# First layer of a two-layer decoder: the next element's norm placed between the MLP's thirds, and its transposes ahead of the last two chunk products

## The chip, the core and the metric

The kernel runs on one core of one Trainium2 chip. Five engines work on their own instruction queues, each in program order, and wait for each other through semaphores: TensorE (PE) does matrix products and transposes into PSUM, VectorE (DVE) and ScalarE (ACT) do elementwise work and read PSUM, GpSimd (POOL) does small work in SBUF, and SyncE (SP) issues DMAs. The metric is the time of one execution in microseconds on the device.

## What is computed

A decoder with two layers of attention, cross attention and feed-forward, each behind a residual and a layer norm, on x of shape 8 x 512 x 256. Only the first sublayer is touched by the change. For each of the 8 batch elements it is, cut from the reference:

```python
x = _layernorm(x + _L0_attn_ref(x, ...), axis=-1)
# _L0_attn_ref, gated linear attention with its own MLP, in short:
xn = layernorm(x, ln1_w, ln1_b)
q, k, v, g = xn @ Wq, xn @ Wk, xn @ Wv, xn @ Wg
gk = log_sigmoid((xn @ Wgk1) @ Wgk2 + bgk2) / 16
h = h * exp(gk_t) + k_t v_t;  o_t = q_t h        # scan over 512 tokens, 4 heads
x1 = x + (rmsnorm(o) * rms_w * silu(g)) @ Wo
y = x1 + square(leaky_relu(layernorm(x1, ln2_w, ln2_b) @ W1 + b1)) @ W2 + b2
```

## The kernel before

`gla_layer` takes the eight elements one after the other, two in flight. An element has 512 tokens as four chunks of 128. All buffers (`x`, `xn`, `xT`, `res`, the work area) exist twice and go by the element's parity, so elements b and b + 2 share them.

One function, `order()`, yields steps (name, element, part), and each engine walks through the same list and issues its own part of each step. So the list sets the order on every engine. In one turn of its loop, c is the element whose attention is computed and b = c - 1 the one that is finished behind it; a step's name is what the engines do for it:

- `first`: the first norm of an element's rows. Part 0 takes the moments on VectorE (lines 189, 193, 203) and the reciprocal root on GpSimd (lines 220, 222); part 1 scales the rows into `xn` on VectorE (line 212).
- `xT`: TensorE turns `xn` (line 148, eight transposes), ScalarE copies it into `xT` (line 248), and VectorE, under the same name, prepares the residual with the second bias added (line 551, the tile `res`), which from element 2 on waits for the store of element c - 2.
- `low`, `q`, `g`, `k`, `v`: projections on TensorE. `square`, `normed`, `onT`, `attn`: the chunk outputs of element b are squared and copied by ScalarE (lines 507, 508), summed on VectorE (622), raised to the power -1/2 on GpSimd (686, 689), scaled on VectorE (626), turned on TensorE (148), gated on VectorE (631) and projected on TensorE (165).
- `second`, `xT2`, `mlp`, `leaky`, `out`: the second norm and the MLP of element b. The hidden layer comes in thirds: ScalarE adds the bias (514, 515), VectorE does the leaky step (647), ScalarE squares (520); `out` on TensorE waits for all three squares.
- `sums`, `exps`, `decayed`: gate sums on VectorE, the exponentials on ScalarE (500 to 503), the decayed keys and queries on VectorE (581 to 594).
- `kdT`, `scores`, `dh`, `o`: the chunk stretch. `scores` i (399) and `o` i (411, 414) are the products of chunk i, with a masked copy of the scores on VectorE (617) between them.
- `last`: the residual and the sublayer's closing layer norm; part 2 scales on VectorE (212) and the store follows.

PSUM has a ring of three banks for all of these ("short") and one bank for `o`; a step that claims a bank waits until the one three claims earlier has been emptied.

Of the kernel before, what the change touches and what calls it, by code (L numbers as in the profile page):

```python
# [252 lines left out]
def gla_layer(nc, A, K, psum, x_in, x_out, weights, SLOTS):  # L253
# [4 lines left out]
    with ExitStack() as ctx:  # L258
# [36 lines left out]
        def order():  # L295
            yield "first", 0, 0
            yield "first", 0, 1
            for b in range(-1, B):
                c = b + 1
                yield "square", b, 0  # L300
                yield "xT", c, 0
                yield "normed", b, 0
                yield "low", c, 0
                yield "q", c, 0
                yield "onT", b, 0
                yield "attn", b, 0
                yield "second", b, 0
                yield "z", c, 0
                yield "soft", c, 0
                yield "second", b, 1  # L310
                yield "g", c, 0
                yield "xT2", b, 0
                yield "k", c, 0
                yield "mlp", b, 0
                yield "sums", c, 0
                yield "leaky", b, 0
                yield "mlp", b, 1
                yield "leaky", b, 1
                yield "mlp", b, 2
                yield "leaky", b, 2  # L320
                yield "exps", c, 0
                yield "decayed", c, 0
                yield "v", c, 0
                yield "out", b, 0
                yield "kdT", c, 0
                yield "last", b, 0
                yield "scores", c, 0
                yield "dh", c, 0
                yield "last", b, 1
                yield "dh", c, 1  # L330
                yield "dh", c, 2
                yield "o", c, 0
                yield "scores", c, 1
                yield "scores", c, 2
                yield "first", c + 1, 0
                yield "o", c, 1
                yield "scores", c, 3
                yield "first", c + 1, 1
                yield "o", c, 2
                yield "o", c, 3  # L340
                yield "last", b, 2

        work = [(what, b, i) for what, b, i in order() if 0 <= b < B]

        with nc.Block() as block:
# [177 lines left out]
            def _(dve):  # L523
# [11 lines left out]
                for what, b, i in work:  # L535
# [3 lines left out]
                        norms["first"].moments(dve, nth, Z["x"])  # L539
                    elif what == "first":  # L540
                        norms["first"].apply(dve, Z["x"], Z["xn"]).then_inc(st.sem("xn1"), 1)
                    elif what == "xT":
                        if b == 0:
                            dve.wait_ge(*K["first_consts_in"])
                            dve.wait_ge(K["made"], 9)
# [2350 lines left out]
```

## Time and profile before

| what | us |
|---|---|
| median of 3 runs | 2825.54 |
| lowest and highest run | 2804.14 and 2825.64 |
| the profiled execution | 2827.11 |
| span of its trace | 2825.4 |
| TensorE busy (share of the span) | 2369.9 (84%) |
| VectorE busy | 1719.1 (61%) |
| ScalarE busy | 1332.5 (47%) |
| GpSimd busy | 367.0 (13%) |

The span reaches from the first to the last instruction in the trace; the profiled execution's own time is 1.7 us longer. The shares are of the whole program of six sublayers; the first one has its own limits, which the rows below show. Line numbers are those of the kernel before.

### The profile page before, as it was taken

Reading aid. Unit: us, or ns where it says so; the run is one execution under the profiler, and the core shown is the slowest. Engines: PE = TensorE matmul, PEld = TensorE weight load, DVE = VectorE, ACT = ScalarE, POOL = GpSimd, SP = SyncE. Lnnn points to the kernel's source line nnn. Section 1 sums busy time; section 2 is a strip of 40 time slices with the busy share of each in tenths; the row PEclk is TensorE's granted clock in tenths of the full one; section 3 lists DMA queues with packets and bytes.
Section 4 is the critical chain, followed back from the end, with each engine's and each line's share of the span. In section 5 each row is a group of like instructions: output and inputs, shape, how many; then the busy total and the mean of one; then the engine's idle time right before and its main releaser. Section 6 shows DMA issues by size and latency. Waiting matters only on the chain. (4 is left out here: it accounts for less than half of the span.)

```text
span 2825.4 us, 32039 instructions
## 1 busy us (share of the span) xinstructions
PE 2369.9 (84%) x11624; PEld 1505.7 (53%) x11624; DVE 1719.1 (61%) x3508; ACT 1332.5 (47%) x1928; POOL 367.0 (13%) x331
## 2 busy tenths in 40 slices
PE   6989898875888888887999789998468888776998
PEld 4666666653333333334566456565355555554886
DVE  5665656643666656663643589898587767852232
ACT  2333333311555545563222566565177887782221
POOL 0000010000000000000056500000112222111000
PEclk7898989966999989999999899998789999998999
DMA  2000000005333333314034511111200000002000
GB/s 77 8 15 15 16 16 15 8 8 153 61 61 66 60 60 61 60 31 162 5 65 66 94 56 69 46 68 45 95 15 31 31 31 30 23 16 75 15 23 23
DMA packets 104948, 132.46 MB, mean 47 GB/s; under 512 B 21748, under 2 KB 87556, under 8 KB 104792
## 3 DMA queue, kind: packets, MB, share of 16 engines
q1 hardware_dynamic: 90440, 115.58, 15.1%
q0 software_dynamic: 11904, 14.69, 3.2%
q8 instruction: 94, 1.54, 0.2%
q10 hardware_dynamic: 2448, 0.14, 0.1%
q14 instruction: 62, 0.51, 0.1%
HBM read 73.69 MB, written 31.20 MB: 37 GB/s over the span
## 5 line engine op out<-in xcount | busy, mean ns | idle before, releaser
L987 DVE TENSOR_REDUCE xattn_tops<-region 128x2 f32<-128x1024 f32 x256 | 306.3, 1220 | 124.8 <-PE region L771 124.7
L924 ACT ACTIVATE xattn_probs<-region 128x1024 f32<-128x1024 f32 x256 | 256.2, 1022 | 125.8 <-PE region L760 124.7
L156 PE MATMUL region<-gla_xT,weights_even 128*128 128x512 f32 (+1 forms) x416 | 202.1, 641 | 19.9 <-ACT gla_xT L248 19.9
L760 PE MATMUL region<-xattn_qs,xattn_ks 49*128 49x512 f32 x512 | 125.7, 493 | 62.2 <-DVE xattn_tops L987 31.4
L156 PE MATMUL region<-mamba_xT,weights_odd 128*128 128x512 f32 x320 | 155.8, 634 | 3.1 <-DVE mamba_xh L1988 3.1
L2489 DVE CUSTOM_DVE_ANT_0 weights_even<-psi_wedge,region,psi_unsign 128x512 f32<-128x512 f32 x128 | 95.4, 746 | 101.2 <-ACT psi_wedge L2323 100.0
L156 PEld LDWEIGHTS region<-gla_xT,weights_even 128*128 128x128 f32 (+1 forms) x416 | 78.0, 194 | 133.4 <-issue 107.7
L789 PE MATMUL region<-xattn_probs,xattn_va 128*32 128x512 f32 x1024 | 142.5, 624 | 1.1 <-ACT xattn_o_T L951 1.1
L771 PE MATMUL region<-xattn_ks,xattn_qs 48*128 48x512 f32 x512 | 124.6, 485 | 13.5 <-DMA xattn_ks<-xattn_khi 9.2
L165 PE MATMUL region<-weights_even,gla_work 128*128 128x256 f32 x512 | 119.7, 394 | 17.6 <-DVE gla_work L631 11.0
L760 PEld LDWEIGHTS region<-xattn_qs,xattn_ks 49*128 49x128 f32 x512 | 48.5, 188 | 140.5 <-DVE xattn_tops L987 71.1
L771 PEld LDWEIGHTS region<-xattn_ks,xattn_qs 48*128 48x128 f32 x512 | 51.5, 197 | 131.9 <-issue 78.7
L1202 PE MATMUL region<-moe_xT,weights_even 128*128 128x512 f32 x256 | 119.4, 611 | 0.0
L165 PEld LDWEIGHTS region<-weights_even,gla_work 128*128 128x128 f32 x512 | 99.4, 197 | 37.1 <-DVE gla_work L631 13.1
L507 ACT ACTIVATE gla_work<-region 128x1024 f32<-128x1024 f32 x8 | 8.2, 1025 | 216.2 <-PE region L414 216.2
L2320 ACT ACTIVATE psi_wedge<-region 128x512 f32<-128x512 f32 x128 | 75.1, 587 | 70.4 <-PE region L2188 51.0
L2323 ACT ACTIVATE psi_wedge<-psi_wedge,psi_g_eps,psi_g_sq 128x512 f32<-128x512 f32 x128 | 104.2, 814 | 4.1
L156 PEld LDWEIGHTS region<-mamba_xT,weights_odd 128*128 128x128 f32 x320 | 63.3, 204 | 77.5 <-issue 73.5
L2665 ACT ACTIVATE ffn_silu<-region 128x512 f32<-128x512 f32 x48 | 28.5, 594 | 159.8 <-PE region L2622 159.8
L2186 PE MATMUL region<-psi_fA 128*128 128x512 f32 x128 | 63.1, 493 | 40.5 <-DVE psi_low L2489 23.9
L2197 PE MATMUL region<-ident,weights_even 128*128 128x128 f32 x512 | 70.3, 290 | 26.5 <-ACT weights_even L2328 26.5
L2328 ACT ACTIVATE weights_even<-weights_even,psi_low 128x512 f32<-128x512 f32 x128 | 90.4, 710 | 0.1
(537 smaller groups left out, 5423.4 us busy)
## 6 DMA issues: line engine op xcount, KB each, us to landing
weights_even<-mamba_cs SPq DMA_DIRECT2D x32, 512.0 KB, 4.7
xattn_qs<-xattn_qhi SPq DMA_DIRECT2D x128, 64.0 KB, 2.3
xattn_ks<-xattn_khi SPq DMA_DIRECT2D x128, 64.0 KB, 2.3
moe_sums<-moe_picked SPq DMA_DIRECT2D x9, 512.0 KB, 8.4
gla_x<-in_x SPq DMA_DIRECT2D x8, 512.0 KB, 3.9
x_after_gla<-gla_res SPq DMA_DIRECT2D x8, 512.0 KB, 2.9
xattn_x<-x_after_gla SPq DMA_DIRECT2D x8, 512.0 KB, 4.1
xattn_ctxT<-in_ctxT SPq DMA_DIRECT2D x8, 512.0 KB, 4.5
```

The lines of the kernel that those rows point to most:

```text
L156: last = st.nc.tensor.matmul(o[0:m, i, :], w[:, c, col + i * P:col + i * P + m], rhs[:, c, :], start=c == 0, stop=c == kc - 1)
L165: last = st.nc.tensor.matmul(o[:, t * D:t * D + D], lhs[:, base + c, t * P:t * P + P], w[:, base + c, :], start=c == 0, stop=c == kc - 1)
L760: last = mm(o[:, r, :], ks[rows, ring(n), a, j * P:j * P + P], qs[rows, ring(n), a, :], start=True, stop=True)
L771: last = mm(o[:, r, :], qs[rows, ring(n), a, t * P:t * P + P], ks[rows, ring(n), a, :], start=True, stop=True)
L789: last = mm(o[32 * g:32 * g + 32, :], vas[b % 2][:, j, 2 * qd + r + 8 * a, :], probs[:, p % 3, a, r, :], start=j == 0, stop=j == NT - 1)
L924: A_(probs[:, p % 3, a, :, :], st.region(f"k{v}")[:], ACT.Exp).then_inc(st.emptying(f"k{v}"), 1)
L987: V.tensor_reduce(tops[:, n % 2, t, a::2], st.region(f"q{u}")[:], AX, ALU.max).then_inc(st.emptying(f"q{u}"), 1)
L1202: last = mm(o[:, a, :], w[:, c, (NE + i) * P:(NE + i) * P + P], xT[:, b, c, :], start=c == 0, stop=c == DC - 1)
L2320: A_(wedge[:, i % 2, :], st.region(f"s{b}_{i}")[:, 0, :], ACT.Relu).then_inc(st.sem("wedge_in"), 1)
L2323: A_(wedge[:, i % 2, :], wedge[:, i % 2, :], ACT.Sqrt, scale=g_sq[:], bias=g_eps[:]).then_inc(st.sem("wedge_root"), 1)
L2328: last = A_(scores[:, k, :], scores[:, k, :], ACT.Exp, scale=-1.0, bias=low[:, b % 2, k:k + 1], accum_out=sums[:, b % 2, k:k + 1])
L2489: V.tensor_tensor_reduce(scores[:, j, :], wedge[:, j % 2, :], st.region(f"s{b}_{j}")[:, 1, :], unsign[:], 1e30, ALU.add, ALU.min, low[:, b ...
```

## The change

Three things move in the list, and one step gets a second name. The two parts of `first` for element c + 1 stand behind the first `leaky` of the MLP instead of in the chunk stretch. `xT` of element c + 1 stands between the last `scores` and the last two `o` of element c, instead of behind the next `square`. What VectorE did under the name `xT` stays where it was, under the new name `biased`. For element 0, `xT` is yielded ahead of the loop.

```diff
--- before.py
+++ after.py
@@ -295,10 +295,11 @@
         def order():
             yield "first", 0, 0
             yield "first", 0, 1
+            yield "xT", 0, 0
             for b in range(-1, B):
                 c = b + 1
                 yield "square", b, 0
-                yield "xT", c, 0
+                yield "biased", c, 0
                 yield "normed", b, 0
                 yield "low", c, 0
                 yield "q", c, 0
@@ -314,6 +315,8 @@
                 yield "mlp", b, 0
                 yield "sums", c, 0
                 yield "leaky", b, 0
+                yield "first", c + 1, 0
+                yield "first", c + 1, 1
                 yield "mlp", b, 1
                 yield "leaky", b, 1
                 yield "mlp", b, 2
@@ -332,10 +335,9 @@
                 yield "o", c, 0
                 yield "scores", c, 1
                 yield "scores", c, 2
-                yield "first", c + 1, 0
                 yield "o", c, 1
                 yield "scores", c, 3
-                yield "first", c + 1, 1
+                yield "xT", c + 1, 0
                 yield "o", c, 2
                 yield "o", c, 3
                 yield "last", b, 2
@@ -539,7 +541,7 @@
                         norms["first"].moments(dve, nth, Z["x"])
                     elif what == "first":
                         norms["first"].apply(dve, Z["x"], Z["xn"]).then_inc(st.sem("xn1"), 1)
-                    elif what == "xT":
+                    elif what == "biased":
                         if b == 0:
                             dve.wait_ge(*K["first_consts_in"])
                             dve.wait_ge(K["made"], 9)
```

TensorE at the end of the attention of element 1, before: the last row of `scores` 3 (399), the last two products (411 and 414, two rows each for each half), then the transposes of element 2's rows (148) and `low` and `q` (156).

```order
L399 MATMUL region0<-weights_odd,gla_work1 128x2x32 x2
L411 MATMUL region3<-gla_Hs1,gla_work1 128x128
L414 MATMUL region3<-gla_work1,gla_ats1 128x64 x2
L411 MATMUL region3<-gla_Hs1,gla_work1 128x128
L414 MATMUL region3<-gla_work1,gla_ats1 128x64 x2
L411 MATMUL region3<-gla_Hs1,gla_work1 128x128
L414 MATMUL region3<-gla_work1,gla_ats1 128x64 x2
L411 MATMUL region3<-gla_Hs1,gla_work1 128x128
L414 MATMUL region3<-gla_work1,gla_ats1 128x64 x2
L148 MATMUL region1<-ident,gla_xn0 128x128 x8
L156 MATMUL region2<-gla_xT0,weights_even 16x512 x2
L156 MATMUL region0<-gla_xT0,weights_even 128x512 x4
```

And now:

```order
L401 MATMUL region0<-weights_odd,gla_work1 128x2x32 x2
L148 MATMUL region1<-ident,gla_xn0 128x128 x8
L413 MATMUL region3<-gla_Hs1,gla_work1 128x128
L416 MATMUL region3<-gla_work1,gla_ats1 128x64 x2
L413 MATMUL region3<-gla_Hs1,gla_work1 128x128
L416 MATMUL region3<-gla_work1,gla_ats1 128x64 x2
L413 MATMUL region3<-gla_Hs1,gla_work1 128x128
L416 MATMUL region3<-gla_work1,gla_ats1 128x64 x2
L413 MATMUL region3<-gla_Hs1,gla_work1 128x128
L416 MATMUL region3<-gla_work1,gla_ats1 128x64 x2
L156 MATMUL region2<-gla_xT0,weights_even 16x512 x2
L156 MATMUL region0<-gla_xT0,weights_even 128x512 x4
```

The eight transposes went ahead of the eight rows of the last two products; behind these `low` follows at once.

VectorE in the MLP of element 0, before: the end of `sums` of element 1 (574), the three `leaky` of element 0 (647) in a row, and the first operation behind the exponentials (581).

```order
L574 TENSOR_TENSOR gla_work1<-gla_work1 128x512
L574 TENSOR_TENSOR gla_work1<-gla_work1 128x768
L574 TENSOR_TENSOR gla_work1<-gla_work1 128x1024
L647 SCALAR_TENSOR_TENSOR gla_work0<-gla_work0 128x1024 x3
L581 TENSOR_TENSOR gla_work1<-gla_work1 128x1024
```

And now, with line numbers higher by two:

```order
L576 TENSOR_TENSOR gla_work1<-gla_work1 128x768
L576 TENSOR_TENSOR gla_work1<-gla_work1 128x1024
L649 SCALAR_TENSOR_TENSOR gla_work0<-gla_work0 128x1024
L189 BN_STATS gla_statsfirst<-gla_x0 128x6 x4
L193 BN_AGGR gla_mvfirst<-gla_statsfirst 128x2 x4
L203 COPY gla_varfirst<-gla_mvfirst 128x4
L212 TENSOR_SCALAR gla_xn0<-gla_x0,gla_mvfirst,gla_rstdfirst 128x256 x4
L649 SCALAR_TENSOR_TENSOR gla_work0<-gla_work0 128x1024 x2
L583 TENSOR_TENSOR gla_work1<-gla_work1 128x1024
```

The whole norm of element 2 stands between the first and the second `leaky`.

VectorE at the end of the attention of element 1, before: the masked copies of `scores` 2 and 3 (617) with the norm of element 2 around them, the scaling of the closing norm (the second 212), the sums of squares (622), the residual (551) and the scaling (626).

```order
L617 COPY_PREDICATED gla_ats1<-tri,region2 128x512
L189 BN_STATS gla_statsfirst<-gla_x0 128x6 x4
L193 BN_AGGR gla_mvfirst<-gla_statsfirst 128x2 x4
L203 COPY gla_varfirst<-gla_mvfirst 128x4
L617 COPY_PREDICATED gla_ats1<-tri,region0 128x512
L212 TENSOR_SCALAR gla_xn0<-gla_x0,gla_mvfirst,gla_rstdfirst 128x256 x4
L212 TENSOR_SCALAR gla_res0<-gla_res0,gla_mvlast,gla_rstdlast 128x256 x4
L622 TENSOR_REDUCE gla_orms1<-gla_work1 128x16
L551 TENSOR_TENSOR gla_res0<-gla_x0,rows 128x1024
L626 TENSOR_TENSOR gla_xn1<-gla_work1,gla_orms1 128x1024
```

And now:

```order
L619 COPY_PREDICATED gla_ats1<-tri,region2 128x512
L619 COPY_PREDICATED gla_ats1<-tri,region0 128x512
L212 TENSOR_SCALAR gla_res0<-gla_res0,gla_mvlast,gla_rstdlast 128x256 x4
L624 TENSOR_REDUCE gla_orms1<-gla_work1 128x16
L553 TENSOR_TENSOR gla_res0<-gla_x0,rows 128x1024
L628 TENSOR_TENSOR gla_xn1<-gla_work1,gla_orms1 128x1024
```

The norm and its scaling are gone from between the copies and the closing norm's scaling.

## Rows read from the trace of the kernel before

**Rows 1.** Timeline of ScalarE, layer 1: start us, us, engine, line, operation, tiles, shapes.

```profile
116.87 2.62 ACT L500 ACTIVATE gla_work<-gla_work 128x1024 f32<-128x1024 f32 x4
...
145.76 1.03 ACT L507 ACTIVATE gla_work<-region 128x1024 f32<-128x1024 f32 x1 [23.37 <-PE region L414]
...
188.38 2.61 ACT L500 ACTIVATE gla_work<-gla_work 128x1024 f32<-128x1024 f32 x4
...
224.49 1.02 ACT L507 ACTIVATE gla_work<-region 128x1024 f32<-128x1024 f32 x1 [30.59 <-PE region L414]
```

**Rows 2.** Timeline of TensorE at an element's end; in brackets idle us, releaser.

```profile
145.64 1.09 PE L148 MATMUL region<-ident,gla_xn 128*128 128x128 f32 x8
...
149.09 7.17 PE L156 MATMUL region<-gla_xT,weights_even 128*16 128x512 f32 x12 [2.36 <-ACT gla_xT L248]
...
156.09 1.04 PE L148 MATMUL region<-ident,gla_xn 128*128 128x128 f32 x8
...
158.51 3.72 PE L165 MATMUL region<-weights_even,gla_work 128*128 128x256 f32 x16 [1.38 <-DVE gla_work L631]
```

**Rows 3.** Busy us by stretch; PEclk is the granted TensorE clock.

```profile
core 0: us, PE busy (x) PEld busy (x) DVE busy (x) ACT busy (x) POOL busy (x), PEclk, DMA share, GB/s
150.00:152.00 2.00, 2.00 (x4) 0.56 (x3) 1.57 (x2) 0.42 (x1) 1.31 (x1) 0.57 0.00 0
202.00:204.00 2.00, 2.00 (x11) 1.88 (x11) 1.45 (x3) 0.00 (x0) 0.00 (x0) 0.50 0.00 0
```

**Rows 4.** Timeline of all engines in an MLP and behind it.

```profile
169.38 13.90 PE L156 MATMUL region<-gla_xT,weights_even 128*128 128x512 f32 x32
...
177.75 1.23 DVE L647 SCALAR_TENSOR_TENSOR gla_work<-gla_work 128x1024 f32<-128x1024 f32 x1 [0.43 <-ACT gla_work L515]
...
181.25 1.23 DVE L647 SCALAR_TENSOR_TENSOR gla_work<-gla_work 128x1024 f32<-128x1024 f32 x1 [2.27 <-ACT gla_work L515]
...
187.12 10.63 PE L165 MATMUL region<-weights_even,gla_work 128*128 128x256 f32 x48 [0.38 <-ACT gla_work L520]
...
193.02 1.23 DVE L581 TENSOR_TENSOR gla_work<-gla_work 128x1024 f32<-128x1024 f32 x1 [7.04 <-ACT gla_work L503]
```

**Rows 5.** Timeline of the other engines at the element's end of rows 2.

```profile
143.08 0.73 DVE L617 COPY_PREDICATED gla_ats<-tri,region 128x512 f32<-128x512 uint32 x1 [0.35 <-PE region L399]
...
145.50 1.37 DVE L212 TENSOR_SCALAR gla_res<-gla_res,gla_mvlast,gla_rstdlast 128x256 f32<-128x256 f32 x4
...
148.12 0.20 POOL L686 TENSOR_SCALAR gla_orms<-gla_orms 128x16 f32<-128x16 f32 x1 [3.96 <-DVE gla_orms L622]
148.41 2.90 POOL L689 TENSOR_TENSOR gla_orms<-gla_orms,neg_half 128x16 f32<-128x16 f32 x1
...
150.43 1.23 DVE L551 TENSOR_TENSOR gla_res<-gla_x,rows 128x1024 f32<-128x1024 f32 x1 [2.39 <-DMA x_after_gla<-gla_res]
...
151.57 1.22 DVE L626 TENSOR_TENSOR gla_xn<-gla_work,gla_orms 128x1024 f32<-128x1024 f32 x1
```

**Rows 6.** Timeline of TensorE, first scores of an element.

```profile
201.17 2.72 PE L399 MATMUL region<-gla_qd,gla_work 128*32 128x64 f32 x16 [2.51 <-DVE gla_work L594]
```

**Rows 7.** Timeline of VectorE, element 0: its first norm, and a later wait.

```profile
5.22 1.40 DVE L189 BATCH_NORM_STATS2 gla_statsfirst<-gla_x 128x6 f32<-128x256 f32 x4
...
8.81 1.38 DVE L212 TENSOR_SCALAR gla_xn<-gla_x,gla_mvfirst,gla_rstdfirst 128x256 f32<-128x256 f32 x4 [1.56 <-POOL gla_rstdfirst L222]
...
42.55 1.22 DVE L581 TENSOR_TENSOR gla_work<-gla_work 128x1024 f32<-128x1024 f32 x1 [4.67 <-ACT gla_work L503]
```

**Rows 8.** Timeline of VectorE and GpSimd at the next element's end.

```profile
226.68 1.21 DVE L551 TENSOR_TENSOR gla_res<-gla_x,rows 128x1024 f32<-128x1024 f32 x1
226.86 1.10 POOL L686 TENSOR_SCALAR gla_orms<-gla_orms 128x16 f32<-128x16 f32 x1 [8.85 <-DVE gla_orms L622]
...
230.98 1.23 DVE L626 TENSOR_TENSOR gla_xn<-gla_work,gla_orms 128x1024 f32<-128x1024 f32 x1 [3.08 <-POOL gla_orms L689]
```

**Rows 9.** Timeline of TensorE, scores of chunks 1 and 2 in two elements.

```profile
136.70 3.36 PE L399 MATMUL region<-weights_odd,gla_work 128*32 128x64 f32 x32
...
208.08 5.82 PE L399 MATMUL region<-gla_qd,gla_work 128*32 128x64 f32 x32
```

## The prediction

> **What bounds the kernel now.** Read first the timeline of ScalarE in the first layer, which shows how long one batch element takes [rows 1]. From an element's first exponential (L500, 116.87) to the squares of its chunk outputs (L507, 145.76) it is 28.9 us, from there to the next element's first exponential (188.38) 42.6 us, together 71.5. The next stretch from L500 to L507 is 36.1 us. Of elements 1 to 7 three have the long form and four the short one. The layer is eight such elements; nothing outside it is touched.
>
> Then read the same stretch engine by engine. At an element's end [rows 2], TensorE turns the next element's rows (L148, 145.64), then waits 2.36 us for ScalarE's copy of them. The 12 passes of `low` and `q` take 7.17 us, since the granted clock is half in part of them, 0.57 as a mean over 150 to 152 us [rows 3], while 32 passes of the same width elsewhere take 13.90, or 0.434 each [rows 4]: 5.2 for twelve. So 2.0 us go to the clock. The turn of the normed attention rows (`onT`, 156.09) comes when `q` is done and not earlier, though VectorE had them ready at 152.79 [rows 5]. In the MLP [rows 4] TensorE runs through from 169.38 to `out` with 0.38 us of waiting, and VectorE has a gap between the first and the second `leaky` of 181.25 - 178.98 = 2.27 us. Behind the MLP, VectorE waits 7.04 us for ScalarE's exponentials (193.02), and TensorE 2.51 us for what VectorE makes of them [rows 6]: this chain from the last `leaky` over the exponentials to `scores` sets the start of the chunk stretch.
>
> **The norm among the thirds.** One norm of the next element, its wait for GpSimd in the middle, takes 8.81 + 1.38 - 5.22 = 4.97 us on VectorE when nothing is put between [rows 7]. The gap that it is put into is 2.27 us long, so the second `leaky` starts 4.97 - 2.27 = 2.7 us later. Queued behind it on VectorE is only that `leaky`, but ScalarE waits for it to square it, and the third third's two bias additions stand behind that square in ScalarE's queue; then follow the third `leaky`, its square, and the table load and exponentials. All of these come 2.7 us later, TensorE's `out` with them (its wait grows from 0.38 to 3.1 us) and the chain to `scores` as well. VectorE's 7.04 us wait doesn't take this up: it waits for ScalarE, which is late itself. The load of the row tile is no obstacle: it is queued when the second norm's rows are done, ahead of `sums`, a whole step before the norm wants it. So **+2.7 us** in each of six elements (1 to 6). In element 0 there is no MLP; the norm falls into VectorE's wait of 4.67 us before L581 [rows 7] and costs 0.3.
>
> In the chunk stretch the norm and its four scalings leave VectorE, about 3.4 us of work. TensorE waits for none of it there: the releaser of VectorE's own waits is TensorE. What is gained is that the closing norm's scalings (L212, 145.50) follow the last masked copy at once (143.08 + 0.73 = 143.81) [rows 5], 1.7 us earlier, and the store with them.
>
> **The rows turned ahead of the last two products.** The eight transposes stand 0.9 us before the squares now, so the chunk's last product and ScalarE's L507 come 0.9 us later (146.66). In return, ScalarE copies the rows while TensorE does the last two products. TensorE starts `low` at 146.6 without a wait, so the clock has no cause to fall there, and `q` ends at 151.8. That is no longer what `onT` waits for. Next in line is the chain of the norm of the chunk outputs: squares, sums on VectorE, GpSimd's power (2.90), the scaling L626. From L507 to L626 it takes 151.57 - 145.76 = 5.81 us in this element [rows 1, 5], and 230.98 - 224.49 = 6.49 in the next one [rows 1, 8]. The difference is GpSimd's first small operation: 0.20 us in one, 1.10 in the other, where VectorE's L551 starts 0.18 us before it instead of waiting 2.39 us for the store. With the store 1.7 us earlier and the sums 0.9 us later, L551 follows the sums at once in every element, so I take 6.49. Then `onT` starts at 146.66 + 6.49 + 1.22 + 0.05 = 154.4 instead of 156.09: **-1.7 us**; with 5.81 it would be -2.4.
>
> The Trainium skill, "SBUF — State Buffer", section "Who interferes with whom", says that a VectorE instruction with two SBUF inputs contends with a GpSimd instruction that reads SBUF. L551 has two such inputs and the rows agree (1.10 against 0.20); by this rule the earlier store is partly given back, and without it the sum below would be lower by 0.7 us in those of the elements that wait for the store today.
>
> **The clock.** Before, TensorE's 2.36 us wait is followed by half clock, and the price of 2.0 us is inside the 156.09. Now there are two waits close together: from 151.8 to 154.4 for the scaled rows, then the eight transposes, then 1.38 us for L631 as today [rows 2]. The clock falls behind these, if at all, on `attn`, and that is on the path: attention, second norm, `xT2`. It costs nothing if the clock holds, 3.7 us if all of `attn` (3.72) runs at half, 2.0 if it is like today's fall. I take **+1.0**, half of today's, since part of a fall lies in the second wait. The new 3.1 us wait before `out` can bring another fall, but `out` has cover: TensorE waits 2.51 us before `scores` anyway, so up to that much costs nothing.
>
> **The sum.** Six elements at 2.7 - 1.7 + 1.0 = 2.0 give +12.0 us. Element 0 has 0.3 for its norm, and at its end a gain that I take as even with its clock: nothing. The profiled execution took 2827.11 us (span 2825.4 and 1.7 around it), 1.6 above the median of 2825.54; +12 on it is 2839, on the median 2837. Without the clock the bounds are 2.7 - 2.4 = +0.3 per element (+2), with a whole `attn` at half 2.7 - 1.7 + 3.7 = 4.7 (+28).
>
> **Rivals.**
> *The chunk stretch keeps its clock (faster).* The granted clock falls to 0.50 at `scores`, behind the 2.51 us wait [rows 3, 6]; 32 passes of scores take 5.82 us then instead of 3.36 [rows 9]. If the clock falls in `out` behind its new wait, `out` ends later, the wait before `scores` shrinks below 1 us, and the cause of the fall is gone. From then on it decides: if the three long stretches become short, 3 x 7.2 = 21.7 us come back, and the time is 2837 - 22 = 2815; the short ones have something to give too (16 passes of scores take 2.72 us at half [rows 6], half of 3.36 is 1.7), which would lead towards 2800. Against it: the wait before `scores` can only shrink where the clock does fall in `out`, which the 3.1 us don't guarantee, and a stretch of small products may lose its clock at a later wait.
>
> *More long stretches (slower by over 1%).* Whether a stretch is long or short isn't set by the order of instructions: it was the same in the 28.9 and the 36.1 us. A shifted period can make all seven long: four more are 4 x 7.2 = 29 us, 2866; two more 2851.
>
> *The gain and the loss cancel.* If L551 doesn't meet GpSimd and the clock holds at `attn`, it is 0.3 per element, 2827.
>
> *The moved transposes are held.* They claim a bank of the three-bank ring that the scores of chunk 1 had, long copied out, and rows that are made a whole MLP earlier, so I see nothing that would hold them. Were they held, the last two products would be late too: 0.9 to 2 us more per element, 2843 to 2849.
>
> **Chances.** My forecast, slower by 2 to 28 us, has 0.55; the chunk stretch that keeps its clock 0.22 (2800 to 2826); cancelling within 2 us 0.08; more long stretches 0.12; held transposes 0.03. The predicted time is 2837. The range is 2812 to 2855: the lower end leaves out the part of the first rival in which the short stretches give too, the upper the case of all long. One per cent is 28 us, about what a measurement of this kernel can tell from no change (its runs lie between 2804 and 2826). Only the extremes pass it: faster 0.03, same 0.88, slower 0.09.
>
> **What would show it.** Right: between the first and the second `leaky` on VectorE a norm of 4.9 us, the second `leaky` 4.9 instead of 2.27 us behind the first, a wait of 2.7 to 3.1 us before `out`; at the element's end no wait before `low`, `onT` released by L626 some 8 us after L507, and GpSimd's small operation near 1.1 us in all middle elements. From L507 to the next L500 it should be 42.6 + 2.7 - 0.9 - 1.7 = 42.7 us and up to 2 for the clock, thus 42.7 to 44.7. Wrong: if `low` still waits, if the second `leaky` is not late, or if the stretches from L500 to L507 change by more than the 0.9 us of the transposes; the last would mean that the clock, not the order, decides.

## The result, and the profile after

The changed kernel takes 2835.11 us (median of 20 runs, 2820.76 to 2845.02), the kernel before beside it 2821.32 (20 runs, 2804.14 to 2829.92). The ratio is 1.0058, with an interval of 1.0042 to 1.0073: slower by 12 to 21 us, 0.6%. That is within the 1% that was called no change, on the slower side of it, and 2 us from the 2837 predicted. Of the runs below, two of the twelve of the kernel fill (3063 and 5399 us) count as slow and are left out of its median.

One execution of the changed kernel was profiled, at 2844.91 us. From the head of its page, the span and the busy us of each engine:

```profile
span 2843.2 us, 32039 instructions
...
PE 2369.5 (83%) x11624; PEld 1500.3 (53%) x11624; DVE 1717.9 (60%) x3508; ACT 1332.3 (47%) x1928; POOL 371.3 (13%) x331
```

TensorE is busy for 0.4 us less than before, and GpSimd alone has more to do, by 4.3 us. So the 17.8 us between the two spans don't show in the totals; they have to be looked for stage by stage.

Timeline of ScalarE in the changed kernel's first layer, as in [rows 1] (lines are higher by two: L502 is an element's first exponential, L509 the squares of its chunk outputs):

```profile
119.42 2.61 ACT L502 ACTIVATE gla_work<-gla_work 128x1024 f32<-128x1024 f32 x4
...
148.28 1.02 ACT L509 ACTIVATE gla_work<-region 128x1024 f32<-128x1024 f32 x1 [1.18 <-PE region L416]
...
193.41 2.61 ACT L502 ACTIVATE gla_work<-gla_work 128x1024 f32<-128x1024 f32 x4
...
222.78 1.02 ACT L509 ACTIVATE gla_work<-region 128x1024 f32<-128x1024 f32 x1 [1.18 <-PE region L416]
...
268.13 2.62 ACT L502 ACTIVATE gla_work<-gla_work 128x1024 f32<-128x1024 f32 x4
...
301.92 1.02 ACT L509 ACTIVATE gla_work<-region 128x1024 f32<-128x1024 f32 x1 [2.18 <-PE region L416]
```

Two lengths are read from such rows all through this part. The *turn* reaches from the squares to the next element's exponentials: 193.41 - 148.28 = 45.1 us, before 42.6 [rows 1]. The *chunk stretch* reaches from the exponentials to the squares: 28.9, 29.4 and 33.8 us in these rows, before 28.9 and 36.1. Over the layer, from all rows of this kind, the seven turns are 315.2 us (before 298.4) and the chunk stretches of elements 1 to 7 together 216.3 (before 223.9). So the turns became longer by 16.8 us and the chunk stretches shorter by 7.6. Each kernel here has one profiled execution, while the runs of one kernel lie 7 to 33 us apart. So the sums over the layer hold for that execution; what repeats from element to element is safer to compare.

The first layer's last TensorE work ends at 659.90 us, before at 652.98: 6.9 of the 17.8 us. Another 10.3 are in the cross attention behind it, which the change doesn't touch: it took 645.7 us in this profile and 635.4 in that of before. In the profiles of the ten kernels below it took between 635.0 and 642.5, so it varies by some us without an edit. The medians, not the two profiles, give the price of the change: 13.8 us. The pair of profiles shows 6.9 of that in the layer; where the rest of the 13.8 lies isn't shown.

An element's end, all engines, timeline of the changed kernel; it answers to [rows 2, 5]:

```profile
148.18 5.52 PE L156 MATMUL region<-gla_xT,weights_even 128*16 128x512 f32 x12
148.28 1.02 ACT L509 ACTIVATE gla_work<-region 128x1024 f32<-128x1024 f32 x1 [1.18 <-PE region L416]
...
150.48 1.22 DVE L553 TENSOR_TENSOR gla_res<-gla_x,rows 128x1024 f32<-128x1024 f32 x1
150.65 1.11 POOL L688 TENSOR_SCALAR gla_orms<-gla_orms 128x16 f32<-128x16 f32 x1 [10.94 <-DVE gla_orms L624]
...
154.77 1.23 DVE L628 TENSOR_TENSOR gla_xn<-gla_work,gla_orms 128x1024 f32<-128x1024 f32 x1 [3.08 <-POOL gla_orms L691]
...
156.05 1.24 PE L148 MATMUL region<-ident,gla_xn 128*128 128x128 f32 x8 [2.36 <-DVE gla_xn L628]
...
158.67 6.18 PE L165 MATMUL region<-weights_even,gla_work 128*128 128x256 f32 x16 [1.38 <-DVE gla_work L633]
```

`low` and `q` start without a wait and run at full clock (5.52 us instead of 7.17). `onT` waits 2.36 us for VectorE's scaled rows, 7.77 us behind the squares instead of 10.33. Then `attn` takes 6.18 us instead of 3.72. The granted clock of the changed kernel, by windows of 2 us (columns as in [rows 3], PEclk the third from the end):

```profile
156.00:158.00 2.00, 1.24 (x8) 0.85 (x8) 0.67 (x1) 0.00 (x0) 0.00 (x0) 0.72 0.00 0
158.00:160.00 2.00, 1.33 (x3) 1.16 (x4) 0.61 (x1) 0.00 (x0) 0.00 (x0) 0.50 0.01 4
...
206.00:208.00 2.00, 1.72 (x16) 1.42 (x16) 2.00 (x3) 0.00 (x0) 0.00 (x0) 1.00 0.00 0
208.00:210.00 2.00, 1.44 (x7) 1.48 (x8) 1.25 (x3) 0.00 (x0) 0.00 (x0) 0.51 0.00 0
```

The clock falls behind the first of the two waits (0.72 as a mean over the window of `onT`), and `attn` runs at the lower of TensorE's two levels (0.50, which is 1.2 GHz). In elements 1 to 6 it takes 6.15 to 6.73 us. The last two windows hold the first `scores` of the next chunk stretch, at full clock, and what follows them, at half.

The MLP and what follows, same timeline; it answers to [rows 4, 6]:

```profile
180.37 1.23 DVE L649 SCALAR_TENSOR_TENSOR gla_work<-gla_work 128x1024 f32<-128x1024 f32 x1 [0.43 <-ACT gla_work L517]
181.52 1.40 DVE L189 BATCH_NORM_STATS2 gla_statsfirst<-gla_x 128x6 f32<-128x256 f32 x4
...
185.00 1.38 DVE L212 TENSOR_SCALAR gla_xn<-gla_x,gla_mvfirst,gla_rstdfirst 128x256 f32<-128x256 f32 x4 [1.47 <-POOL gla_rstdfirst L222]
...
186.30 1.22 DVE L649 SCALAR_TENSOR_TENSOR gla_work<-gla_work 128x1024 f32<-128x1024 f32 x1
...
192.16 10.63 PE L165 MATMUL region<-weights_even,gla_work 128*128 128x256 f32 x48 [2.80 <-ACT gla_work L522]
...
198.06 1.23 DVE L583 TENSOR_TENSOR gla_work<-gla_work 128x1024 f32<-128x1024 f32 x1 [7.04 <-ACT gla_work L505]
...
206.20 1.72 PE L401 MATMUL region<-gla_qd,gla_work 128*32 128x64 f32 x16 [2.51 <-DVE gla_work L596]
```

The second `leaky` starts 5.93 us behind the first instead of 3.50 (181.25 - 177.75): 2.43 later. ScalarE's square waits for it, `out` waits 2.80 us instead of 0.38, and VectorE's wait of 7.04 us for the exponentials is unchanged. In these rows the 2.51 us wait before the first `scores` is unchanged too.

That is not so in every element. In three of the six MLPs with the norm among the thirds, the clock falls in `out` behind its 2.80 us wait: it takes 12.31, 13.59 and 13.68 us there, and 10.63 in the others as in the kernel before. The first of the three:

```profile
118.16 12.31 PE L165 MATMUL region<-weights_even,gla_work 128*128 128x256 f32 x48 [2.80 <-ACT gla_work L522]
...
132.21 1.72 PE L401 MATMUL region<-weights_odd,gla_work 128*32 128x64 f32 x16 [0.86 <-DVE gla_work L596]
```

The later end of `out` shortens the wait before the first `scores` to 0.86 us in this element and to none that the rows show in the other two. The first `scores` start 12.8 to 13.2 us behind the exponentials in all three, against 12.8 where `out` keeps its clock.

### The profile page after: what moved, and what is told of

The parts are those of the page before. It is cut to its first block and busy times, and to the rows that moved or that the text cites. A ratio compares the mean times of both kernels' runs of the same rounds, so it can differ in the third digit from the quotient of the medians.

```text
span 2843.2 us, 32039 instructions
## 1 busy us (share of the span) xinstructions
PE 2369.5 (83%) x11624; PEld 1500.3 (53%) x11624; DVE 1717.9 (60%) x3508; ACT 1332.3 (47%) x1928; POOL 371.3 (13%) x331
## 5 line engine op out<-in xcount | busy, mean ns | idle before, releaser
L989 DVE TENSOR_REDUCE xattn_tops<-region 128x2 f32<-128x1024 f32 x256 | 306.3, 1220 | 130.7 <-PE region L773 130.6
L156 PE MATMUL region<-gla_xT,weights_even 128*128 128x512 f32 (+1 forms) x416 | 189.0, 607 | 4.4 <-ACT gla_xT L248 4.4
L165 PE MATMUL region<-weights_even,gla_work 128*128 128x256 f32 x512 | 144.8, 453 | 32.0 <-ACT gla_work L522 21.0
L165 PEld LDWEIGHTS region<-weights_even,gla_work 128*128 128x128 f32 x512 | 117.3, 232 | 59.3 <-ACT gla_work L522 24.7
L773 PE MATMUL region<-xattn_ks,xattn_qs 48*128 48x512 f32 x512 | 127.4, 496 | 12.8 <-DMA xattn_ks<-xattn_khi 8.4
L248 ACT ACTIVATE gla_xT<-region,columns 128x512 f32<-128x512 f32 x32 | 23.1, 774 | 180.9 <-PE region L148 180.9
L2667 ACT ACTIVATE ffn_silu<-region 128x512 f32<-128x512 f32 x48 | 28.5, 594 | 159.0 <-PE region L2624 159.0
```

The lines of the kernel that those rows point to most:

```text
L156: last = st.nc.tensor.matmul(o[0:m, i, :], w[:, c, col + i * P:col + i * P + m], rhs[:, c, :], start=c == 0, stop=c == kc - 1)
L165: last = st.nc.tensor.matmul(o[:, t * D:t * D + D], lhs[:, base + c, t * P:t * P + P], w[:, base + c, :], start=c == 0, stop=c == kc - 1)
L773: last = mm(o[:, r, :], qs[rows, ring(n), a, t * P:t * P + P], ks[rows, ring(n), a, :], start=True, stop=True)
L989: V.tensor_reduce(tops[:, n % 2, t, a::2], st.region(f"q{u}")[:], AX, ALU.max).then_inc(st.emptying(f"q{u}"), 1)
```

## The experiments

**Theory:** the norm among the thirds costs its overhang over the 2.27 us gap, because the second `leaky`, `out` and the exponentials are behind it; the turned rows give back less than that; and TensorE's clock on `attn` takes the rest. **Rival:** the granted clock in the chunk stretches, not the order, makes the difference. In the diffs, lines are of the changed kernel unless another is named. Kernels called "fill" or "held" leave nothing out; they add products on TensorE whose results nobody reads.

**norm_only**: the norm's new place alone, with the rows turned behind the squares as before.

```diff
 yield "first", 0, 1
-yield "xT", 0, 0
...
 yield "square", b, 0
+yield "xT", c, 0
 yield "biased", c, 0
...
 yield "scores", c, 3
-yield "xT", c + 1, 0
 yield "o", c, 2
```

> The norm between the thirds as in the changed kernel, the rows turned where they were before (behind the squares). Theory (the norm among the thirds costs by itself, about 2.4 us in each of six elements): the wait before out is 2.8 us instead of 0.38 as in the changed kernel, TensorE waits 2.4 us before low as before, and the time is 14 us over the kernel before, some 2835. Rival (the loss comes from the moved transposes and the clock behind them): near the kernel before, 2821 to 2825.

Measured: 2829.88 us (12 runs; before beside it 2818.57), ratio 1.0047 [1.0022, 1.0073]: 11.3 us more, where 14 were expected. Its turns are 307.3 us together, between 41.0 and 46.1, and its chunk stretches 218.3. Timeline of TensorE in this kernel, first `low` at an element's end, and from another stretch `out`:

```profile
141.59 5.52 PE L156 MATMUL region<-gla_xT,weights_even 128*16 128x512 f32 x12 [2.48 <-ACT gla_xT L248]
...
180.40 12.31 PE L165 MATMUL region<-weights_even,gla_work 128*128 128x256 f32 x48 [2.80 <-ACT gla_work L521]
```

The wait before `out` is the same 2.80 us, so it belongs to the norm's place and not to the turned rows. The wait before `low` is back (2.48), but behind it the clock holds in this element (5.52). The moved rows add little: the intervals of the two kernels overlap, and this one's mean effect lies lower by 0.1%. The 11.3 us of the medians don't show in the profiled layer: its last TensorE work ends at 647.0 us, before that of the kernel before (653.0), as its chunk stretches are short in this execution, element 0's too (28.5 us instead of 36.3).

**norm_in_exps**: the norm moved on, behind the third `leaky`, where VectorE waits 7.04 us for the exponentials.

```diff
 yield "leaky", b, 0
-yield "first", c + 1, 0
-yield "first", c + 1, 1
 yield "mlp", b, 1
 yield "leaky", b, 1
 yield "mlp", b, 2
 yield "leaky", b, 2
+yield "first", c + 1, 0
+yield "first", c + 1, 1
 yield "exps", c, 0
```

> The changed kernel with the next element's norm behind the third leaky instead of the first, so in VectorE's 7.04 us wait for the exponentials. Theory (the norm delays the second leaky, and 4.9 us fit into 7.04): the wait before out is 0.38 us again, nothing else moves, and the time is 6 x 2.4 = 14.5 us below the changed kernel, some 2820. Rival (the loss lies in the turned rows and their clock): it stays near 2835.

Measured: 2851.51 us (6 runs), ratio 1.0118 [1.0070, 1.0166]: slower, where a gain was expected. The mechanism held all the same. Timeline of this kernel, TensorE at `out` and at the first `scores`, then ScalarE:

```profile
188.22 10.63 PE L165 MATMUL region<-weights_even,gla_work 128*128 128x256 f32 x48 [0.39 <-ACT gla_work L522]
...
202.27 2.35 PE L401 MATMUL region<-gla_qd,gla_work 128*32 128x64 f32 x16 [2.51 <-DVE gla_work L596]
```

```profile
189.48 2.62 ACT L502 ACTIVATE gla_work<-gla_work 128x1024 f32<-128x1024 f32 x4
...
225.50 1.02 ACT L509 ACTIVATE gla_work<-region 128x1024 f32<-128x1024 f32 x1 [2.00 <-PE region L416]
...
268.23 2.62 ACT L502 ACTIVATE gla_work<-gla_work 128x1024 f32<-128x1024 f32 x4
```

In these rows `out` waits 0.39 us again, and the turn is 268.23 - 225.50 = 42.7 us, 2.4 below that of the changed kernel: the norm's price is gone. But the chunk stretch is 225.50 - 189.48 = 36.0 us, and that is so in all seven elements (elements 1 to 7: 35.8 to 36.3, together 251.8 instead of 216.3). The clock by windows in that stretch:

```profile
204.00:206.00 2.00, 2.00 (x9) 1.84 (x10) 1.35 (x3) 0.00 (x0) 0.00 (x0) 0.50 0.00 0
...
220.00:222.00 2.00, 2.00 (x11) 2.00 (x11) 1.66 (x5) 0.00 (x0) 0.00 (x0) 0.50 0.00 0
```

Here the rival decides: 0.50 near its start and again near its end, and 35 us more in the chunk stretches than in the changed kernel, against 15 saved in the turns (300.3 instead of 315.2) and 6.4 in the stretch of element 0. In all seven, `out` keeps its clock (10.63 us) and the wait before the first `scores` is 2.51 us.

**fill**: the wait before `onT` filled with two useless products, of the width of `q`'s, into `onT`'s own bank, to hold the clock for `attn`.

```diff
+o = st.claim(f"onT{b}")
+if b + 1 < B:
+    for n in range(2):
+        mm(o[:, n % DC, :], wg[:, 0, 0:P], bufs[(b + 1) % 2]["xT"][:, 0, :], start=True, stop=True)
...
```

> The changed kernel with two products of 128x512 into the bank of onT, overwritten by the transposes and of no use, in the wait before onT (1.7 of its 2.36 us). Theory (attn takes 6.18 instead of 3.72 us because TensorE idles before it and the granted clock falls): attn takes 3.7 us again, onT starts when it did, and the time is up to 7 x 2.46 = 17 us below the changed kernel, some 2818 to 2823. Rival (the clock falls for the wait behind the transposes, or attn's delay is not on the path): attn stays above 5 us or the time stays near 2835.

Measured: 2828.39 us (median of ten runs), ratio 1.0056 [1.0025, 1.0086]. Timeline of TensorE in this kernel (a product counts as two passes, so two are x4):

```profile
239.68 1.88 PE L423 MATMUL region<-gla_xT,weights_even 128*128 128x512 f32 x4
...
242.19 1.09 PE L427 MATMUL region<-ident,gla_xn 128*128 128x128 f32 x8 [0.63 <-DVE gla_xn L635]
...
244.67 3.72 PE L165 MATMUL region<-weights_even,gla_work 128*128 128x256 f32 x16 [1.38 <-DVE gla_work L640]
```

In elements 1 to 6 `attn` takes 3.72 us again, and the turns of elements 1 to 5 are 42.5, all seven together 297.8: the 2.5 us on `attn` were the clock's, and one filled wait takes them away. In element 0, `attn` still takes 5.41 us. The 17 us that were expected didn't come: the chunk stretches grew to 225.2 us together, so that the last squares stand 8.0 us earlier than in the changed kernel, and the ratios of the two kernels (1.0056 and 1.0058) don't tell them apart.

**biased_late**: VectorE's residual (L553) behind the scaling of the chunk outputs, out of GpSimd's way.

```diff
 yield "square", b, 0
-yield "biased", c, 0
 yield "normed", b, 0
+yield "biased", c, 0
 yield "low", c, 0
```

> The changed kernel with the residual's addition (L553) behind the scaling of the normed outputs (L628) on VectorE. Theory (the addition makes GpSimd's small operation 1.1 instead of 0.2 us): that operation takes 0.2 us, onT starts 0.9 us earlier in six elements, and the time is 5 us below the changed kernel, some 2830, too little to tell by the time alone. Rival: the operation stays at 1.1 us, the time at 2835.

Measured: 2839.01 us (6 runs), ratio 1.0089 [1.0054, 1.0123]. Timeline of GpSimd and TensorE in this kernel:

```profile
153.81 0.21 POOL L688 TENSOR_SCALAR gla_orms<-gla_orms 128x16 f32<-128x16 f32 x1 [10.94 <-DVE gla_orms L624]
...
158.32 1.09 PE L148 MATMUL region<-ident,gla_xn 128*128 128x128 f32 x8 [1.46 <-DVE gla_xn L628]
```

GpSimd's small operation is down from 1.11 to 0.21 us and the wait before `onT` from 2.36 to 1.46, both by 0.9. So the contention is real and costs 0.9 us in that chain. This is what the Trainium skill, "SBUF — State Buffer", section "Who interferes with whom", states of two SBUF inputs beside a GpSimd read; the trace agrees. The time is not lower, where 5 us were expected: the turns together are 306.3 us, 8.9 less than in the changed kernel though element 0's is 2.4 longer (`attn` waits 5.19 us there), and the chunk stretches 222.8, 6.5 more.

Against the changed kernel, the chunk stretches of these four moved by 2.0, 35.5, 8.9 and 6.5 us together, and the turns by 7.8, 14.9, 17.4 and 8.9: what an order saves or costs can drown in the stretches. The next kernels are meant to hold the clock in both places, so that the order itself can be compared. **before_held** is the kernel before with two useless products ahead of `low` and two ahead of the first `scores`. **after_held** is the changed kernel with two ahead of `onT`, three ahead of `out` and two ahead of the first `scores`. **exps_held** is norm_in_exps with two ahead of `onT` and two ahead of the first `scores`. The part that they share, at `scores`:

```diff
+o = st.claim(f"at{b}_{i}")
...
+    for n in range(2):
+        mm(o[:, 1, :], wg[:, 0, 0:P], Z["xT"][:, 0, :], start=True, stop=True)
...
```

> The kernel before with two products of 128x512 of no use (1.7 us) in TensorE's wait before low and two in its wait before scores 0, into banks that the next step overwrites or leaves unread. Theory (the clock in the chunk stretch depends on TensorE's wait before scores, not on the order of instructions): the granted clock stays 1.00 there, all stretches from the exponentials to the squares take 28 us or less, and of elements 1 to 7 three lose 7 us and all lose some: 25 to 40 us below the kernel before, some 2785 to 2800. Rival (the clock falls for the small products themselves): stretches of 36 us stay, and the time is near 2820.

> The changed kernel with such products in its waits before onT (two), before out (three) and before scores 0 (two). Theory (with the clock held everywhere, the difference between the two orders is that of the waits alone: 2.4 us for the norm among the thirds in six elements, the boundary even): some 15 us above before_held, and stretches from squares to exponentials of 42.6 us against 40.4 there. Rival (what the change costs is the clock): equal to before_held within 5 us.

> The norm in VectorE's wait for the exponentials (norm_in_exps), with such products before onT (two) and before scores 0 (two). Theory (norm_in_exps was slow by its clock in the chunk stretches, all of 36 us, though its order is the better one): all chunk stretches under 30 us, 7 x 7 us below norm_in_exps and some 15 us below after_held, about 2795. Rival (that order is slow by something else): it stays above after_held.

Measured, the kernel before beside them being 2819.85:

| kernel | us (runs) | ratio [interval] | seven turns | chunk stretches 1 to 7 |
|---|---|---|---|---|
| before_held | 2796.39 (6) | 0.9916 [0.9889, 0.9942] | 287.1 | 217.7 |
| after_held | 2804.14 (12) | 0.9949 [0.9925, 0.9974] | 296.1 | 218.9 |
| exps_held | 2791.00 (6) | 0.9902 [0.9877, 0.9927] | 286.7 | 205.1 |

Useless work makes each of the orders faster: the kernel before by 23 us, the change by 31, norm_in_exps by 60. With the waits filled the change costs 8 us against before_held by the medians, about half of the 15 expected; the turns carry it (9.0 us), and the chunk stretches differ by 1.2. exps_held is the fastest of the three, 13 us below after_held, and beats both kernels.

The clock is not held everywhere, though. The expectation for before_held, all stretches at 28 us or less, missed: four of its seven take 33.0 to 33.6, and so do four of after_held, while exps_held has one of 32.0. The first `scores` are at full clock in all of them (1.71 or 1.72 us); the longer stretches lose it at `scores` 2 or 3. And in three elements of exps_held, `attn` takes 5.3 us. So single elements that keep their clock are compared below. Timeline of exps_held, VectorE behind the third `leaky`, TensorE ahead of `scores`, and ScalarE's marks from element 3 on:

```profile
178.52 1.38 DVE L212 TENSOR_SCALAR gla_xn<-gla_x,gla_mvfirst,gla_rstdfirst 128x256 f32<-128x256 f32 x4 [1.48 <-POOL gla_rstdfirst L222]
...
182.15 1.22 DVE L593 TENSOR_TENSOR gla_work<-gla_work 128x1024 f32<-128x1024 f32 x1 [2.25 <-ACT gla_work L515]
...
190.31 1.72 PE L404 MATMUL region<-gla_qd,gla_work 128*32 128x64 f32 x16 [0.79 <-DVE gla_work L606]
```

```profile
248.40 2.62 ACT L512 ACTIVATE gla_work<-gla_work 128x1024 f32<-128x1024 f32 x4
...
277.26 1.02 ACT L519 ACTIVATE gla_work<-region 128x1024 f32<-128x1024 f32 x1 [1.18 <-PE region L419]
...
317.38 2.62 ACT L512 ACTIVATE gla_work<-gla_work 128x1024 f32<-128x1024 f32 x4
```

VectorE's 7.04 us wait took the whole norm up and is still 2.25 us long. The chunk stretch is 28.86 us and the turn 40.12 in these rows.

**combo_held**: exps_held with the residual late as in biased_late, and with the next element's rows turned in the wait before the first `scores`, one useless product beside them.

```diff
 yield "kdT", c, 0
 yield "last", b, 0
+yield "xT", c + 1, 0
 yield "scores", c, 0
...
 yield "scores", c, 3
-yield "xT", c + 1, 0
 yield "o", c, 2
```

> exps_held with the eight transposes of the next element's rows in TensorE's wait before scores 0 (with one product of no use there) instead of ahead of the last two products, and the residual's addition behind L628. Theory: the squares come 0.9 us earlier and GpSimd's small operation takes 0.2 us: 1.8 us less per element, 11 to 13 us below exps_held, about 2783. Rival (another engine becomes the bound at the element's end): equal to exps_held.

Measured: 2866.61 us (6 runs), ratio 1.0158 [1.0125, 1.0191]; the chunk stretches of elements 1 to 6 are 39.4 to 40.6 us, all seven together 278.4. The expectation missed. Timeline of TensorE:

```profile
201.13 1.04 PE L148 MATMUL region<-ident,gla_xn 128*128 128x128 f32 x8
206.07 2.08 PE L398 MATMUL region<-gla_xT,weights_even 128*128 128x512 f32 x2 [3.90 <-DVE gla_res L664]
208.07 2.94 PE L404 MATMUL region<-gla_qd,gla_work 128*32 128x64 f32 x16
```

The transposes fit the wait, but they claim a bank of the ring of three, so the claim of `scores` falls on the bank of `out`, and TensorE waits 3.90 us until VectorE has emptied it (L664), longer than the wait that was to be used; the useless product and `scores` then run at the lower clock (2.94 us for 16 passes; 1.72 in exps_held).

**rows_back_held**: exps_held with the rows turned behind the squares as before, and the useless products ahead of `low` and `scores`. **exps_biased_held**: exps_held with the residual late.

```diff
--- exps_held
+++ rows_back_held
-yield "xT", 0, 0
...
+yield "xT", c, 0
...
-yield "xT", c + 1, 0
--- exps_held
+++ exps_biased_held
-yield "biased", c, 0
 yield "normed", b, 0
+yield "biased", c, 0
```

> exps_held with the rows turned behind the squares again, as in the kernel before (products of no use before low instead of before onT, and before scores 0). It differs from exps_held in the place of the transposes, from before_held in the place of the norm. Theory (at held clock the boundary is even, and the norm costs nothing in the wait for the exponentials nor in the chunk stretch): within 5 us of exps_held (2791) and of before_held (2796). Rival (the turned rows are a gain of their own): 10 us or more above exps_held.

> exps_held with the residual's addition behind L628. Theory (GpSimd's small operation takes 0.2 instead of 1.1 us, and onT starts 0.9 us earlier in six elements): some 5 us below exps_held, about 2786; turns from squares to exponentials of 39.5 us. Rival (the products of no use before onT are now late for it): equal to exps_held.

Measured, before beside them 2818.41: rows_back_held 2801.39 us (6 runs), 0.9935 [0.9913, 0.9956]; its turns are 288.3 and its chunk stretches 206.1, against 286.7 and 205.1 in exps_held. The layers' ends in the two profiles are 3.1 us apart (613.7 and 610.7), the medians 10, and the intervals overlap, so the times don't settle whether the turned rows' place is worth under 5 us or 10. Single elements that keep their clock do. ScalarE's marks of rows_back_held and of after_held:

```profile
104.62 2.62 ACT L511 ACTIVATE gla_work<-gla_work 128x1024 f32<-128x1024 f32 x4
...
132.66 1.02 ACT L518 ACTIVATE gla_work<-region 128x1024 f32<-128x1024 f32 x1 [22.52 <-PE region L425]
...
173.65 2.61 ACT L511 ACTIVATE gla_work<-gla_work 128x1024 f32<-128x1024 f32 x4
```

```profile
184.41 2.61 ACT L521 ACTIVATE gla_work<-gla_work 128x1024 f32<-128x1024 f32 x4
...
213.27 1.02 ACT L528 ACTIVATE gla_work<-region 128x1024 f32<-128x1024 f32 x1 [1.18 <-PE region L419]
...
255.81 2.62 ACT L521 ACTIVATE gla_work<-gla_work 128x1024 f32<-128x1024 f32 x4
```

| element at full clock | norm | rows turned | chunk stretch | turn |
|---|---|---|---|---|
| before_held, 6 | chunk stretch | behind the squares | 28.04 | 40.99 |
| rows_back_held, 1 | behind the third `leaky` | behind the squares | 28.04 | 40.99 |
| exps_held, 3 | behind the third `leaky` | before the last products | 28.86 | 40.12 |
| after_held, 2 | among the thirds | before the last products | 28.86 | 42.54 |

The norm costs nothing in the chunk stretch or behind the third `leaky`, and 2.42 us among the thirds. The turned rows' new place takes 0.87 us from the turn and adds 0.82 to the stretch: it is even.

exps_biased_held takes 2791.14 (6 runs), 0.9895 [0.9869, 0.9921], the time of exps_held, as its rival had it, though not for the rival's reason: `onT` starts 7.0 us behind the squares (6.9 in biased_late, without the products). Its turns are 5.1 us less together (281.6), which is the balance of three things: GpSimd's 0.9 us in six elements; `attn` back at 3.72 us in the three elements where it took 5.3; and 5.1 us more in element 0, where `attn` waits 5.15 us instead of 1.38, since on VectorE the residual and the three memsets issued ahead of it now stand in front of the gating, and then runs at the lower clock (6.74 us). Its chunk stretches took 8.7 more (213.8, mostly 28.9 and 33 us alternating).

## Why the prediction was right, step by step

*The norm among the thirds.* The step held, with 2.42 us in place of 2.7: the second `leaky` is late by 2.43, `out` by 2.42. The norm fills 186.30 - 181.52 = 4.78 us between the two starts, against the 4.97 taken from element 0: the norm alone is 4.86 (185.00 + 1.38 - 181.52, with 0.09 less of waiting for GpSimd), and its end overlaps the next start by 0.08. Moving the norm behind the third `leaky` removes 2.4 us from the turn, in norm_in_exps as in exps_held, and VectorE's 7.04 us wait takes it up there.

*The turned rows.* 7.77 us instead of 10.33 from the squares to `onT`, -2.56; with the 0.9 us that the squares were to come later, -1.66 against -1.7. The size is right, but what is gained is the clock: `low` and `q` take 5.52 us instead of 7.17. Where the clock is held in both orders, the place alone is even (-0.87 in the turn, +0.82 in the stretch). The chain L509 to L628 is 6.49 us as taken, with GpSimd's small operation at 1.11; biased_late shows that it would be 0.9 shorter with the residual elsewhere.

*The clock on `attn`.* This term was mis-sized: taken as +1.0, "half of today's, since part of a fall lies in the second wait". It measured 6.18 - 3.72 = 2.46, and 0.20 more on the transposes ahead of it (1.24 for 1.04). The clock is down before `attn` starts, and two thirds of the bound of 3.7 were paid; elements 2 to 6 show 2.4 to 3.0. So the 1.65 us that the clock gave back at `low` and `q` were lost again here, and 1 us more. In elements 1 to 6 fill takes the loss away whole, so it is the clock and nothing else.

*The turn as a whole.* Forecast 42.7 to 44.7, measured 45.1 in this element, outside the forecast: 2.43 for the norm, -2.56 for `onT` behind the squares, 0.20 and 2.46 for the clock make +2.5 on 42.6. The sum per element, 2.0 in the forecast, is 2.43 - 1.66 + 2.66 = 3.4 by the rows, or some 20 us in six elements.

*The chunk stretches.* They were forecast to grow by 0.9 us and otherwise stay, and a change by more than that was named as the sign that the clock, not the order, decides. That sign came. Before, four stretches took 28.9 us and three 36.1; now six take 28.9 to 33.8 and one 36.0, and their sum fell by 7.6 us. The 0.9 itself shows only where the clock is held (0.82).

*The first rival.* Its mechanism took place in three of the six MLPs with the norm among the thirds: `out` lost its clock behind the new wait (12.31 to 13.68 us instead of 10.63), the wait before `scores` fell from 2.51 to 0.86 us or less, and the first `scores` kept full clock. It does not make a stretch short for sure, since the three that follow take 28.9, 33.8 and 29.5 us. Over all kernels but combo_held, elements 1 to 7, a stretch behind a wait of 2.5 us takes 28.8 to 29.4 us (11 of 28) or 35.8 to 36.3 (17 of 28); one behind a wait under 1 us, late `out` or filled, takes 28.0 to 29.5 (30 of 49) or 32.0 to 33.8 (19 of 49), and none 36. So the wait before the first `scores` is one cause of the 36 us stretches, since none is left where it is short or filled; it is not the only place where the clock falls.

*The total.* In the two profiles the layer is longer by 6.9 us, where 12 were forecast: 16.8 more in the turns, 7.6 less in the chunk stretches of elements 1 to 7, 0.3 less in element 0's and 1.8 less behind the last squares. The clock term was too small and the stretches, put at almost nothing, went the other way, two errors of opposite sign. The medians moved by 13.8, and no trace shows the difference to 6.9. That the time came within 2 us of 2837 is in part luck.

*More long stretches.* It didn't happen in the profiled execution of the changed kernel, but norm_in_exps shows that it can: seven of seven, from an edit that leaves TensorE's own order untouched, in a kernel where `out` keeps its clock and every wait before `scores` is 2.51 us. About the 7 us each that the prediction named were paid.

*The gain and the loss cancel.* Neither condition came: GpSimd's small operation took 1.11 us, and the clock fell on `attn`.

*Held transposes.* Not in this change: the eight transposes run without a wait. In combo_held they do too, but their claim makes the first `scores` wait for a bank, a delay that the prediction did not look at.

*Open.* Behind the same 2.51 us wait, one stretch is short and another long with the same instructions. What decides between the two, and why the clock falls at `scores` 2 or 3 in the stretches of 33 us, isn't shown.

## What to carry to other kernels

Work that is moved off one chain should go into the waiting engine's longest wait, after subtracting: the same norm cost 2.4 us in a gap of 2.3 and nothing in one of 7.0. Where TensorE waits a few microseconds several times per period, as here, an edit can also move its clock, and the clock's answer (7 us per stretch here) covers the order's (1 to 3 us). Compare orders with the waits filled by products of no use, and then by single periods that keep full clock in both kernels. A step that claims a bank of a ring shifts every later claim; count whose bank the next claim falls on before moving it.

## What the runs showed of the hardware that was not expected

- Products that nobody reads, two of 128x512 (1.88 us) in each of two waits per element, make a finished kernel faster by 0.8% (2819.85 to 2796.39), and a better order that had been slower by 1.2% faster by 1.0% (norm_in_exps and exps_held).
- The same instructions in the same order take 28.9 or 36.1 us from one element to the next in one execution of the kernel before: in the long stretch the granted clock is 0.50 in all windows from 202 to 224 us, in the short one it is back at 1.00 from 138 us on.
- A later end of the work ahead can go with a shorter stretch behind it: where `out` ran at the lower clock, it took 1.6 to 3.1 us longer, the wait before `scores` shrank from 2.51 us to 0.94 or less, and none of the 14 stretches behind it was of the 36 us kind (after, norm_only, fill and biased_late).
- A GpSimd operation on 128x16 values takes 0.20 us alone and 1.10 to 1.11 beside VectorE's addition of two SBUF tiles (0.21 again when that was moved away).
